# Graph-network kernel: the last thirds of two source blocks through two 64-column halves of the array

## The chip, the cores and the metric

The kernel runs on one core of a Trainium2 chip. The metric is the device time of one execution in microseconds (us). The engines are TensorE (PE, whose weight loads the profile lists apart as PEld), VectorE (DVE), ScalarE (ACT), GpSimd (POOL) and SyncE (SP).

## The reference, cut to what matters

The whole computation is an edge network over 200,000 edges and 12,500 nodes with 64 features, a layer norm, two graph layers ("SAGE") and a last layer norm. The change lies in the two graph layers, in the sum over edges that each of them begins with:

```python
def _sage_layer(x, src, dst, deg_inv, Wl, bl, Wr):
    n = x.shape[0]
    agg = jax.ops.segment_sum(x[src], dst, num_segments=n) * deg_inv
    h = agg @ Wl.T + bl + x @ Wr.T
    norm = jnp.maximum(jnp.linalg.norm(h, axis=-1, keepdims=True), EPS)
    return jax.nn.relu(h / norm)
...
h = _sage_layer(x, src, dst, deg_inv, Wl0, bl0, Wr0)
h = _sage_layer(h, src, dst, deg_inv, Wl1, bl1, Wr1)
```

`dst` is sorted. For each edge the row of its source node has to be taken, and rows with one destination have to be added.

## The kernel before, in words

Most of the kernel's time goes to the stage of the edge network ahead of the graph layers; it is not touched. What follows is the sum over edges of one graph layer, which the kernel does twice, and which is called the block stage here.

The edges are split in two sets. Most of them go a dense way. The destinations are cut into 16 superblocks (SBS), the nodes into 98 source blocks of 128 rows (BLOCKS). A step t is one source block b = t % 98 of one superblock i = t // 98, so a layer has 1568 steps. The features of a source block are held as three bf16 pieces of 64 columns each (high, middle and low part of the fp32 number), 192 columns side by side in `pieces`.

1. `rows_of(t)` (L1549 to L1559) multiplies the 0/1 matrix `at_src` by the 192 columns of the block. This places the rows of the block on 128 edge slots, in a PSUM bank of `psA`. Two steps, a pair, share a bank; there are two banks (AR = 2).
2. ScalarE casts a pair's 2 x 192 columns to bf16, into `rows16` (L1539).
3. `apply(t)` (L1561 to L1575) multiplies these rows by the 0/1 matrix `at_dst` of 512 columns, which adds each slot onto its destination. The weights are the rows; 128 columns of them hold the high and the middle piece (into `psHM`, where the high sum is in partitions 0 to 63 and the middle sum in 64 to 127). The low piece has 64 columns only, is padded with 64 columns of zeros, and goes into `psL`. Over the 98 blocks of a superblock both banks accumulate.

VectorE makes `at_src`, seven steps at a time (`sources`, L1450), and `at_dst`, one step at a time and eight steps ahead (`destinations`, L1457). At the fifth step of the next superblock it adds the superblock's sums onto `acc` in SBUF (`add_dense`, L1486): the low sum, the high sum, and the middle sum. The middle sum lies in the upper partitions, so ScalarE first copies it down into `midsum` (`middle`, L1532, after the third cast of the next superblock).

The remaining edges go an indexed way, in ten groups of 512 for each superblock (POOLG = 10). GpSimd gathers their source rows from HBM, four indirect DMAs of 128 rows to a group, 640 to a layer (L1423). VectorE makes a 0/1 matrix for a group (`compare`, L1470), TensorE multiplies the gathered rows by it (`sums`, L1577: four fp32 products, each listed by the profile as two instructions, with weights of 64 columns), and VectorE adds the result onto `acc` (`add_sums`, L1481).

The order on each engine is written out by hand. TensorE has, for each pair j, the two `rows_of` of pair j, and then the two `apply` of pair j - 1. After step TAKE[m] of a superblock (10, 19, 29, 39, 49, 59, 68, 78, 88, 98) come the `sums` of group m, which wait for the gathers (`t_gat`) and for the 0/1 matrix. VectorE stands two steps further at `add_sums` and waits there for TensorE. The gathers of GpSimd wait for VectorE to be at a certain step (`t_at`, L1421), and for the `sums` of a superblock earlier.

The weight columns and the output partition of a product decide how the array is used: with 128 weight columns as one, with 64 as two halves, the output's partitions 0 to 63 or 64 to 127 naming the half.

Of the kernel before, what the change touches and what calls it, by code (L numbers as in the profile page):

```python
# [18 lines left out]
BF16 = mybir.dt.bfloat16  # L19
# [4 lines left out]
P = 128  # L24
N = 12500
E = 200000
D = 64
# [10 lines left out]
BLOCKS = -(-N // P)  # L38
# [4 lines left out]
SPAN = 512  # L43
NA = N + SPAN
POOLG = 10
# [7 lines left out]
AR = 2  # L53
LEAD = 8
DR = 14
PW = XPCS * 64
# [22 lines left out]
def build(nc, x, src, dst, ea, W1f, b1f, W2f, b2f, W1p, b1p, W2p, b2p, Wc1, bc1, Wc2, bc2,  # L79
# [11 lines left out]
    with ctx:  # L91
# [5 lines left out]
        def tmp(name, shape, dt=F32):  # L97

            return stage[0].enter_context(nc.sbuf_tensor(name, shape, dt))
# [1236 lines left out]
            at = same.index(m)  # L1336
            return same[at - 1] - (POOLG if at == 0 else 0)

        ADDS = POOLG + 3

        for layer in range(2):
            oneh = tmp(f"oneh{layer}", [P, 4, TILES, W])
# [3 lines left out]
            laneb = tmp(f"laneb{layer}", [P, 3, RING, P], F16)  # L1346
            at_src = tmp(f"at_src{layer}", [P, 2, RING, P], BF16)
            at_dst = tmp(f"at_dst{layer}", [P, DR, SPAN], BF16)
            rows16 = tmp(f"rows16{layer}", [P, AR, 2, 4 * D], BF16)
            metaf = tmp(f"metaf{layer}", [P, BLOCKS])  # L1350
            midsum = tmp(f"midsum{layer}", [D, SPAN])
            frm = (x1, h1)[layer]
            L = f"L{layer}_"
            edge_sems.clear()
# [1 line left out]
            def lsem(name):  # L1356
                return esem(L + name)
# [9 lines left out]
            t_acc = lsem("acc")  # L1367
# [6 lines left out]
            t_at = lsem("at")  # L1374
            t_A = lsem("A")
            t_cp = lsem("cp")
            t_pad = lsem("pad")
            t_src = lsem("src")
            t_ln = [lsem(f"ln{b}") for b in range(3)]
            t_ap = lsem("ap")  # L1380
# [15 lines left out]
            with nc.Block() as block:  # L1396
# [31 lines left out]
                def _(dve):  # L1428
# [8 lines left out]
                    dve.wait_ge(t_prep, 3)  # L1437
                    dve.tensor_scalar(base[:, 0:PEG], base0[:, 0:PEG], -float(W), None, ALU.add)

                    dve.memset(rows16[:, :, :, PW:4 * D], 0.0).then_inc(t_pad, 1)  # L1440
                    for c in range(BLOCKS // XB):
                        own_b = slice(c * XB, (c + 1) * XB)
                        dve.wait_ge(t_hi, c + 1)
# [42 lines left out]
                    def add_dense(i):  # L1486
                        at = dve.value_load(base_i[0:1, SBG * i:SBG * i + 1], min_val=0, max_val=N)
                        dve.wait_ge(t_ap, BLOCKS * i + BLOCKS)
                        add_window(at, psL[i % 2][0:D, :], SPAN, i, POOLG)
                        add_window(at, psHM[i % 2][0:D, :], SPAN, i, POOLG + 1)  # L1490
                        dve.wait_ge(t_ms, i + 2)
                        add_window(at, midsum[:, :], SPAN, i, POOLG + 2)

                    places_of(0)
                    sources(0)
# [26 lines left out]
                @block.scalar  # L1522
                def _(act):
                    act.sem_inc(t_ms, 1)
                    for c in range(BLOCKS // XB):
                        own_b = slice(c * XB, (c + 1) * XB)
                        act.wait_ge(t_xf[c % 3], 16 * (c // 3 + 1))
                        act.copy(pieces[:, own_b, 0:D], xf[:, c % 3, :, :]).then_inc(t_hi, 1)
                        act.wait_ge(t_rest, c + 1)
                        act.copy(pieces[:, own_b, D:2 * D], xf[:, c % 3, :, :]).then_inc(t_mid, 1)  # L1530

                    def middle(i):  # L1532
                        act.wait_ge(t_acc, ADDS * i + ADDS)
                        act.wait_ge(t_ap, BLOCKS * i + BLOCKS)
                        act.copy(midsum[:, :], psHM[i % 2][D:2 * D, :]).then_inc(t_ms, 1)

                    for j in range(STEPS // 2):
                        act.wait_ge(t_A, 2 * j + 2)
                        act.copy(rows16[:, j % AR, :, 0:PW],  # L1539
                                 psA[j % AR][:, 0:2 * PW].rearrange("p (h k) -> p h k", h=2)).then_inc(t_cp, 1)  # L1540
                        if j % (BLOCKS // 2) == 2 and j > 2:
                            middle(j // (BLOCKS // 2) - 1)
                    middle(SBS - 1)

                @block.tensor
                def _(pe):
# [11 lines left out]
                        pe.matmul(psA[j % AR][:, (t % 2) * PW:(t % 2 + 1) * PW], at_src[:, (t // RING) % 2, t % RING, :],  # L1558
                                  pieces[:, b, :], start=True, stop=True).then_inc(t_A, 1)  # L1559

                    def apply(t):  # L1561
                        i, b = t // BLOCKS, t % BLOCKS
                        j = t // 2
                        if t % 2 == 0:
                            pe.wait_ge(t_cp, j + 1)
                        if t == 0:
                            pe.wait_ge(t_pad, 1)
                        pe.wait_ge(t_at, t + 1)
                        if b == 0 and i >= 2:
                            pe.wait_ge(t_acc, ADDS * (i - 1) + ADDS - 1)  # L1570
                            pe.wait_ge(t_ms, i)
                        pe.matmul(psHM[i % 2][:, :], rows16[:, j % AR, t % 2, 0:2 * D], at_dst[:, t % DR, :],  # L1572
                                  start=(b == 0), stop=(b == BLOCKS - 1))
                        pe.matmul(psL[i % 2][:, :], rows16[:, j % AR, t % 2, 2 * D:4 * D], at_dst[:, t % DR, :],  # L1574
                                  start=(b == 0), stop=(b == BLOCKS - 1)).then_inc(t_ap, 1)  # L1575

                    def sums(i, m):  # L1577
                        pe.wait_ge(t_one, POOLG * i + (m + 1))
# [9 lines left out]
                    for j in range(STEPS // 2 + 1):  # L1588
                        if j < STEPS // 2:
                            rows_of(2 * j)  # L1590
                            rows_of(2 * j + 1)
                        if j >= 1:
                            for t in (2 * j - 2, 2 * j - 1):
                                apply(t)
                                for m in range(POOLG):
                                    if turn(t, TAKE, m) is not None:
                                        sums(turn(t, TAKE, m), m)
# [279 lines left out]
```

## Time and profile before

| | |
|---|---|
| time, median of 3 runs | 7638.08 us (7635.99 to 7638.25) |
| profiled execution, span | 7625.5 us |
| of it, block stage of the first graph layer | 5373.2 to 6372.8, 999.6 us |
| of it, block stage of the second graph layer | 6505.9 to 7502.0, 996.1 us |
| TensorE busy in the two stages | 928.2 and 931.8 us |
| VectorE busy in them | 647.2 and 648.9 us |
| ScalarE busy in them | 384.1 and 383.6 us |
| GpSimd busy in them | 789.5 and 788.9 us |

The span is the profiled execution's own time as the trace has it, from the first to the last instruction; the median of the runs is 12.6 us above it, which is what lies around the span. In rows of the timeline the first number is the start from the beginning of the span in us, the second how long, `xN` stands for N instructions merged, and a bracket tells how long the engine was idle before and what ended that. Products are pipelined: a product's length in the profile holds its way through the array, so what one costs in a stream is read from the distance between two starts. 0.30 us of GpSimd between two gathers is listed as idle, since issuing counts as no work; the next gather starts no sooner than that.

### The profile page before, as it was taken

The numbers are of one execution on the slowest core, as the hardware profiler recorded it, in microseconds if no ns is written. First come the engines' busy times: TensorE is split into PE (matmuls) and PEld (weight loads), VectorE is DVE, ScalarE is ACT, GpSimd is POOL, SyncE is SP. The second block draws the span as 40 slices with busy tenths as digits, with TensorE's granted clock in tenths as the row PEclk, the third lists the DMA queues.
The fourth block names the chain that finished last, engine by engine and source line by source line (L and its number), as shares of the span: only waits on it lengthen the run. The fifth ranks groups of instructions, "written<-read, shape, count | busy, mean of one in ns | idle before, by whom it ended". The sixth has DMA issues, their size and how long they took to land. (4 is left out here: it accounts for less than half of the span.)

```text
span 7625.5 us, 142560 instructions
## 1 busy us (share of the span) xinstructions
PE 6712.5 (88%) x40064; PEld 5245.1 (69%) x40296; DVE 4552.1 (60%) x17372; ACT 2224.3 (29%) x4883; POOL 5904.4 (77%) x4715
## 2 busy tenths in 40 slices
PE   5888998998898998998898898989799997899995
PEld 4777877777787877877787787876455555455554
DVE  5777777777777777633333333326666664666666
ACT  2222222222222222222222222225333334333334
POOL 5888888888888888888888888874688885678876
PEclk7777777777777777767766767768899997999996
DMA  5333333333333333322222222223333334333234
GB/s 133 34 34 35 34 34 35 33 35 35 34 35 34 34 35 35 33 28 28 27 27 27 28 27 27 27 24 121 82 76 73 75 74 64 79 76 75 74 75 70
DMA packets 718022, 374.05 MB, mean 49 GB/s; under 512 B 550672, under 2 KB 668197, under 8 KB 717459
## 3 DMA queue, kind: packets, MB, share of 16 engines
q0 software_dynamic: 319648, 158.18, 20.8%
q1 hardware_dynamic: 395649, 210.89, 10.8%
q8 instruction: 121, 1.98, 0.1%
q10 hardware_dynamic: 2482, 2.00, 0.1%
q14 instruction: 122, 1.00, 0.0%
HBM read 289.60 MB, written 81.09 MB: 49 GB/s over the span
## 5 line engine op out<-in xcount | busy, mean ns | idle before, releaser
L666 POOL DMA_INDIRECT future<-sbuf,sidx x1564 | 2487.5, 1590 | 485.3 <-issue 457.9
L652 POOL DMA_INDIRECT gbuf<-in_x_dram,gidx x1564 | 1590.7, 1017 | 484.0 <-issue 469.2
L1574 PE MATMUL bank<-at_dst,rows 128*128 128x512 bf16 x3136 | 1201.6, 383 | 13.8 <-ACT rows L1539 1.3
L1572 PE MATMUL bank<-at_dst,rows 128*128 128x512 bf16 x2904 | 1115.5, 384 | 0.0
L1539 ACT CAST rows<-bank 128x384 bf16<-128x384 f32 x1568 | 749.6, 478 | 1227.6 <-PE bank L1558 1226.8
L1423 POOL DMA_INDIRECT gb<-x,nidx x640 | 789.5, 1234 | 246.8 <-issue 142.9
L1423 POOL DMA_INDIRECT gb<-h,nidx x640 | 788.9, 1233 | 239.9 <-issue 144.8
L1461 DVE TENSOR_SCALAR at_dst<-iota,metaf 128x512 bf16<-128x512 f16 x3136 | 941.2, 352 | 3.3 <-PE bank L1574 1.6
L978 PEld LDWEIGHTS bank<-w1pe,featT 96*128 96x128 f32 x3128 | 722.6, 269 | 305.8 <-issue 305.3
L979 PE MATMUL bank<-w1px,srcT 65*128 65x128 f32 x3128 | 815.7, 354 | 0.0
L978 PE MATMUL bank<-w1pe,featT 96*128 96x128 f32 x3128 | 815.7, 354 | 0.0
L961 PE MATMUL bank<-ident,gbuf 128*64 128x128 f32 x1564 | 295.1, 322 | 476.8 <-DMA gbuf<-in_x_dram,gidx 476.6
L979 PEld LDWEIGHTS bank<-w1px,srcT 65*128 65x128 f32 x3128 | 681.0, 268 | 0.0
L971 PE MATMUL bank<-featT,wwin 97*128 97x512 f32 x782 | 623.0, 890 | 0.0
L919 PE MATMUL bank<-msg,equal 128*128 128x64 f32 x3128 | 612.1, 359 | 0.0
L1558 PEld LDWEIGHTS bank<-wide,at_src 128*128 128x128 bf16 x3136 | 296.4, 99 | 422.5 <-DVE at_src L1454 72.4
L1558 PE MATMUL bank<-wide,at_src 128*128 128x192 bf16 x3136 | 522.0, 249 | 71.2 <-DVE at_src L1454 71.2
L919 PEld LDWEIGHTS bank<-msg,equal 128*128 128x128 f32 x3128 | 547.6, 264 | 36.5
L961 PEld LDWEIGHTS bank<-ident,gbuf 128*64 128x64 f32 x1564 | 162.3, 125 | 567.4 <-issue 558.6
L885 PE MATMUL bank<-comb,hid 128*128 128x64 f32 x3128 | 550.0, 335 | 0.0
L831 DVE TENSOR_TENSOR hid<-hid,bank 128x512 f32<-128x512 f32 x391 | 265.9, 680 | 430.0 <-ACT hid L866 429.8
L885 PEld LDWEIGHTS bank<-comb,hid 128*128 128x128 f32 x3128 | 517.1, 250 | 2.6
(260 smaller groups left out, 11113.6 us busy)
## 6 DMA issues: line engine op xcount, KB each, us to landing
laneb<-lanes SPq DMA_DIRECT2D x448, 224.0 KB
gbuf<-in_x_dram,gidx POOLq DMA_INDIRECT x1564
comb<-in_edge_attr_dram SPq DMA_DIRECT2D x391, 64.0 KB
future<-sbuf,sidx POOLq DMA_INDIRECT x1564, 3.2
blkb<-blkrow SPq DMA_DIRECT2D x240, 98.0 KB
future<-zero POOLq DMA_DIRECT2D x16, 800.0 KB, 17.9
fut<-future SPq DMA_DIRECT2D x100, 125.0 KB
gb<-x,nidx POOLq DMA_INDIRECT x644, 2.9
```

Source lines behind the costliest of these rows:

```text
L652: pool.indirect_dma_start(out=gbuf[:, b, q, :], out_offset=None, in_=x[:, :], in_offset=bass.IndirectOffsetOnAxis(ap=gidx[:, b, q:q + 1], ...
L666: pool.indirect_dma_start(out=future[q][:, :], out_offset=bass.IndirectOffsetOnAxis(ap=sidx[:, b, q:q + 1], axis=0), in_=sbuf[:, b, q, :], ...
L885: pe.matmul(psS[:, 0:W], hidp[:, b, q * P:(q + 1) * P], comb[:, b, q, 0:W], start=(q == 0), stop=(q == TILES - 1))
L919: last = pe.matmul(psD[:, q * D:(q + 1) * D], equal[:, b, q, :], msg[:, b, q, :], start=True, stop=True)
L978: pe.matmul(psP[:, tile], featT[0:W + DE, b, tile], w1pe[:, :], start=True, stop=False)
L979: last = pe.matmul(psP[:, tile], srcT[:, b, tile], w1px[:, :], start=False, stop=True)
L1423: pool.indirect_dma_start(out=gb1[:, m, q, :], out_offset=None, in_=frm[:, :], in_offset=bass.IndirectOffsetOnAxis(ap=nidx[:, i % 2, m, q: ...
L1461: dve.tensor_scalar(at_dst[:, t % DR, :], iota16[:, :], metaf[:, b:b + 1], None, ALU.is_equal).then_inc(t_at, 1)
L1539: act.copy(rows16[:, j % AR, :, 0:PW], psA[j % AR][:, 0:2 * PW].rearrange("p (h k) -> p h k", h=2)).then_inc(t_cp, 1)
L1558: pe.matmul(psA[j % AR][:, (t % 2) * PW:(t % 2 + 1) * PW], at_src[:, (t // RING) % 2, t % RING, :], pieces[:, b, :], start=True, stop=True ...
L1572: pe.matmul(psHM[i % 2][:, :], rows16[:, j % AR, t % 2, 0:2 * D], at_dst[:, t % DR, :], start=(b == 0), stop=(b == BLOCKS - 1))
L1574: pe.matmul(psL[i % 2][:, :], rows16[:, j % AR, t % 2, 2 * D:4 * D], at_dst[:, t % DR, :], start=(b == 0), stop=(b == BLOCKS - 1)).then_in ...
```

## The change

Of each pair, the two products of the low piece, padded to 128 weight columns, become two products of 64 weight columns. The first writes `psL` in partitions 0 to 63, the second in partitions 64 to 127, so they use different halves of the array; both move 512 columns as before. The sum of the low piece is then in two parts, of even and of odd steps. `middle` copies the upper part down too (the buffer `midsum` becomes `upper`, for two), and `add_dense` has a fourth addition. `apply` takes a pair: first the two products of 128 columns, then the two of 64. The columns of zeros, their `memset` and its semaphore are gone. Where TAKE is even, `sums` comes after the pair and no longer between its two steps.

```diff
-        ADDS = POOLG + 3
+        ADDS = POOLG + 4
...
-            rows16 = tmp(f"rows16{layer}", [P, AR, 2, 4 * D], BF16)
+            rows16 = tmp(f"rows16{layer}", [P, AR, 2, PW], BF16)
...
-            midsum = tmp(f"midsum{layer}", [D, SPAN])
+            upper = tmp(f"upper{layer}", [D, 2, SPAN])
...
-                    dve.memset(rows16[:, :, :, PW:4 * D], 0.0).then_inc(t_pad, 1)
...
-                        add_window(at, midsum[:, :], SPAN, i, POOLG + 2)
+                        add_window(at, upper[:, 0, :], SPAN, i, POOLG + 2)
+                        add_window(at, upper[:, 1, :], SPAN, i, POOLG + 3)
...
-                        act.copy(midsum[:, :], psHM[i % 2][D:2 * D, :]).then_inc(t_ms, 1)
+                        act.copy(upper[:, 0, :], psHM[i % 2][D:2 * D, :])
+                        act.copy(upper[:, 1, :], psL[i % 2][D:2 * D, :]).then_inc(t_ms, 1)
...
-                    def apply(t):
-                        i, b = t // BLOCKS, t % BLOCKS
-                        j = t // 2
-                        if t % 2 == 0:
-                            pe.wait_ge(t_cp, j + 1)
-                        if t == 0:
-                            pe.wait_ge(t_pad, 1)
-                        pe.wait_ge(t_at, t + 1)
-                        if b == 0 and i >= 2:
-                            pe.wait_ge(t_acc, ADDS * (i - 1) + ADDS - 1)
-                            pe.wait_ge(t_ms, i)
-                        pe.matmul(psHM[i % 2][:, :], rows16[:, j % AR, t % 2, 0:2 * D], at_dst[:, t % DR, :],
-                                  start=(b == 0), stop=(b == BLOCKS - 1))
-                        pe.matmul(psL[i % 2][:, :], rows16[:, j % AR, t % 2, 2 * D:4 * D], at_dst[:, t % DR, :],
-                                  start=(b == 0), stop=(b == BLOCKS - 1)).then_inc(t_ap, 1)
+                    def apply(j):
+                        i = 2 * j // BLOCKS
+                        pe.wait_ge(t_cp, j + 1)
+                        for t in (2 * j, 2 * j + 1):
+                            b = t % BLOCKS
+                            pe.wait_ge(t_at, t + 1)
+                            if b == 0 and i >= 2:
+                                pe.wait_ge(t_acc, ADDS * (i - 1) + ADDS - 2)
+                                pe.wait_ge(t_ms, i)
+                            pe.matmul(psHM[i % 2][:, :], rows16[:, j % AR, t % 2, 0:2 * D], at_dst[:, t % DR, :],
+                                      start=(b == 0), stop=(b == BLOCKS - 1))
+                        for t in (2 * j, 2 * j + 1):
+                            b, half = t % BLOCKS, t % 2
+                            pe.matmul(psL[i % 2][half * D:(half + 1) * D, :], rows16[:, j % AR, half, 2 * D:3 * D],
+                                      at_dst[:, t % DR, :], start=(b < 2), stop=(b >= BLOCKS - 2)).then_inc(t_ap, 1)
...
                         if j >= 1:
+                            apply(j - 1)
                             for t in (2 * j - 2, 2 * j - 1):
-                                apply(t)
                                 for m in range(POOLG):
```

On TensorE, at the first two sets of `sums` of the first superblock (L1558 is `rows_of`, L1572 the high and middle piece, L1574 the low piece, L1584 `sums`), before:

```order
L1574 MATMUL bank<-at_dst,rows 128x512
L1584 MATMUL bank<-oneh,gb 64x64 x4
L1558 MATMUL bank<-wide,at_src 128x192 x2
L1572 MATMUL bank<-at_dst,rows 128x512
L1574 MATMUL bank<-at_dst,rows 128x512
L1572 MATMUL bank<-at_dst,rows 128x512
L1574 MATMUL bank<-at_dst,rows 128x512
L1558 MATMUL bank<-wide,at_src 128x192 x2
```

The same place of the changed kernel, where the high and middle piece are L1570 and the low piece is still L1574:

```order
L1570 MATMUL bank<-at_dst,rows 128x512 x2
L1574 MATMUL bank<-at_dst,rows 64x512 x2
L1584 MATMUL bank<-oneh,gb 64x64 x4
L1558 MATMUL bank<-wide,at_src 128x192 x2
L1570 MATMUL bank<-at_dst,rows 128x512 x2
L1574 MATMUL bank<-at_dst,rows 64x512 x2
L1558 MATMUL bank<-wide,at_src 128x192 x2
```

The products of a pair are grouped by their number of weight columns: 128 for the `rows_of` and L1570, 64 for L1574. `sums`, with 64 as well, now follows on products of 64.

On VectorE, the end of a superblock, before (L1479 is `add_window`, L1461 `destinations`, L1472 `compare`):

```order
L1461 TENSOR_SCALAR at_dst<-iota,metaf 128x512 x2
L1487 TENSOR_LOAD base_i
L1487 ISA x2
L1479 ISA
L1479 TENSOR_TENSOR acc<-acc,bank 64x512 x2
L1479 TENSOR_TENSOR acc<-acc,midsum 64x512
L1472 TENSOR_TENSOR oneh<-window,rel 128x256
```

And in the changed kernel, where these lines are L1477, L1459, L1485 and L1470:

```order
L1459 TENSOR_SCALAR at_dst<-iota,metaf 128x512 x2
L1485 TENSOR_LOAD base_i
L1485 ISA x2
L1477 ISA
L1477 TENSOR_TENSOR acc<-acc,bank 64x512 x2
L1477 TENSOR_TENSOR acc<-acc,upper 64x512 x2
L1470 TENSOR_TENSOR oneh<-window,rel 128x256
```

One addition of 64 x 512 has joined the three; what follows it on VectorE is as it was. GpSimd and SyncE issue what they did, in the same order.

## Rows read from the trace of the kernel before

**Rows 1.** The two block stages: us, busy us by engine, clock, DMA.

```profile
5373.20:6372.80 999.60, 928.18 (x5861) 513.27 (x5977) 647.19 (x2185) 384.14 (x800) 789.49 (x640) 0.99 0.34 73
6505.90:7502.00 996.10, 931.82 (x5860) 515.69 (x5976) 648.86 (x2185) 383.55 (x799) 788.91 (x640) 0.98 0.34 73
```

**Rows 2.** Costliest groups: line, count | busy us, mean ns | idle before.

```profile
L1423 POOL DMA_INDIRECT gb<-x,nidx x640 | 789.5, 1234 | 246.8 <-issue 142.9
L1574 PE MATMUL bank<-at_dst,rows 128*128 128x512 bf16 x3136 | 1201.6, 383 | 13.8 <-ACT rows L1539 1.3
```

**Rows 3.** Who TensorE waited for, 5373 to 7500: us in total, times, longest.

```profile
PE bank L1584 <- DMA gb<-x,nidx: 64.0, 59, 3.9
PE bank L1584 <- DMA gb<-h,nidx: 57.2, 41, 3.2
```

**Rows 4.** Line 1423, one layer: ns min/median/max, first and last start.

```profile
L1423 POOL DMA_INDIRECT gb<-x,nidx x640: 947/952/3919, 5374.3 to 6365.7; - x160
```

**Rows 5.** Timeline, TensorE, a pair of steps: start us, us, what.

```profile
5957.05 0.33 PE L1558 MATMUL bank<-wide,at_src 128*128 128x192 bf16 x2
5957.22 0.38 PE L1572 MATMUL bank<-at_dst,rows 128*128 128x512 bf16 x1
5957.43 0.38 PE L1574 MATMUL bank<-at_dst,rows 128*128 128x512 bf16 x1
5957.65 0.38 PE L1572 MATMUL bank<-at_dst,rows 128*128 128x512 bf16 x1
5957.86 0.38 PE L1574 MATMUL bank<-at_dst,rows 128*128 128x512 bf16 x1
5958.08 0.33 PE L1558 MATMUL bank<-wide,at_src 128*128 128x192 bf16 x2
```

**Rows 6.** Timeline, TensorE, indexed sums between two pairs.

```profile
5960.95 0.38 PE L1574 MATMUL bank<-at_dst,rows 128*128 128x512 bf16 x1
5961.26 0.68 PE L1584 MATMUL bank<-oneh,gb 128*64 128x64 f32 x8
5961.87 0.34 PE L1558 MATMUL bank<-wide,at_src 128*128 128x192 bf16 x2
```

**Rows 7.** TensorE, that set from its second instruction; its last alone.

```profile
5961.36 0.57 PE L1584 MATMUL bank<-oneh,gb 128*64 128x64 f32 x7
5961.72 0.22 PE L1584 MATMUL bank<-oneh,gb 128*64 128x64 f32 x1
```

**Rows 8.** Timeline, a weight load beside the products of Rows 5.

```profile
5957.22 0.10 PEld L1574 LDWEIGHTS bank<-at_dst,rows 128*128 128x128 bf16 x1
```

**Rows 9.** Timeline, VectorE and GpSimd, a long gather.

```profile
5531.18 0.21 DVE L1479 TENSOR_TENSOR acc<-acc,bank 64x64 f32 x1 [1.37 <-PE bank L1584]
5531.32 0.60 DVE L1461 TENSOR_SCALAR at_dst<-iota,metaf 128x512 bf16<-128x512 f16 x2
5533.07 1.65 DVE L1461 TENSOR_SCALAR at_dst<-iota,metaf 128x512 bf16<-128x512 f16 x6
5531.67 3.61 POOL L1423 DMA_INDIRECT gb<-x,nidx  x1 [0.31 <-issue]
5535.59 0.95 POOL L1423 DMA_INDIRECT gb<-x,nidx  x1 [0.30 <-issue]
```

**Rows 10.** Who VectorE waited for, 5373 to 7500.

```profile
DVE acc L1479 <- PE bank L1584: 602.5, 287, 5.5
DVE at_src L1454 <- PE bank L1558: 75.3, 149, 2.2
```

**Rows 11.** Timeline, ScalarE, at the end of a superblock.

```profile
5500.02 0.58 ACT L1535 COPY midsum<-bank 64x512 f32<-64x512 f32 x1
5500.63 0.48 ACT L1539 CAST rows<-bank 128x384 bf16<-128x384 f32 x1
```

**Rows 12.** Timeline, TensorE, at the same place.

```profile
5501.21 0.33 PE L1558 MATMUL bank<-wide,at_src 128*128 128x192 bf16 x2
```

**Rows 13.** VectorE's wide additions, by form, 5373 to 7500.

```profile
L1479 DVE TENSOR_TENSOR acc<-acc,midsum 64x512 f32 x31 | 21.8, 703 | 3.2
```

## What the change does to the time, predicted before it was run

> **What bounds the kernel now.** The change touches only the two block stages, so I first cut these out of the table by stretches. They take 999.6 and 996.1 us, at a granted clock of 0.99 and 0.98, which is practically the 2.4 GHz level [rows 1]. TensorE is busy for 93% of them and looks like the bound. But its busy time is a sum of pipelined lengths, and GpSimd's share of 79% leaves something out: between two gathers lies 0.30 us of issuing that counts as idle. So the second view is the groups: 640 gathers a layer, 1.234 us on average [rows 2]. With 0.305 between them (the 0.30 or 0.31 that stands before each in the timeline [rows 9]) they make 640 x 1.539 = 985 us. The first gather starts at 5374.3, the last at 6365.7 and ends about one us later [rows 4]: 992 us. GpSimd thus has some 7 us of real leisure in a layer. It is the bound, and TensorE shows it: 100 times it waits in front of `sums` for a gather to land, 64.0 and 57.2 us a layer [rows 3].
>
> Now TensorE's own need. A pair goes from 5957.05 to 5958.08, that is 1.03 us, of which the two `rows_of` take 0.17 and each of the four products 0.215 [rows 5]. A set of `sums` takes 0.70 us: the last product of the pair starts at 5960.95 and would be followed at 5961.165, and the next `rows_of` starts at 5961.87 [rows 6]. So a layer is 784 x 1.03 + 160 x 0.70 = 808 + 112 = 920 us, and with 64 of waiting and some 15 at both ends we are at the 999.6.
>
> Why are gathers 1.234 us on average, when their median is 0.952? The longest takes 3.9 [rows 4]. The timeline shows one of 3.61 us: it starts at 5531.67, just as VectorE begins an uninterrupted run (5531.18 to 5534.72) and ends 0.56 us after that run [rows 9]. So a gather can be held until VectorE pauses. That costs 640 x (1.234 - 0.952) = 180 us a layer. VectorE's runs start when it gets the result of `sums` (602.5 us of waiting, 287 times), and are broken where `at_src` must wait for `rows_of` (75.3 us, 149 times) [rows 10].
>
> **The switch between 128 and 64 columns.** The low piece goes to 64 weight columns in the middle of a stream of 128, and `sums` already does that in the kernel before. Its eight instructions start at 5961.26, 0.095 us after the product before it would have been through. The second starts at 5961.36, 0.10 later, the last at 5961.72: six intervals of 0.058 [rows 6, 7]. The first interval is longer than the others by about 0.045 us; I take this for a weight load that nothing hides. From the last start, 0.058 for its own work and 0.095 until the `rows_of` at 5961.87. A visit to 64 columns thus costs 0.095 + 0.045 + 0.095 = 0.235 us beside its work, and of the 0.70 us only 0.465 is work.
>
> **The change on TensorE.** Two products of 0.215 (0.43) go out of a pair. In come the visit (0.235), the second half's start after the first (I take the 0.058 at which products with 64 weight columns follow each other [rows 7]) and one stream of 0.215, if the halves work side by side: 0.508. A pair grows by 0.08 to 1.11 us. `sums` now follows on 64 columns, so its way in is free, and its way out is the one already counted with the pair: 0.465 in place of 0.70. Layer: 784 x 0.08 = +63, 160 x 0.235 = -38, so +25 us, 945 in place of 920. No row shows two products in different halves. The bounds: second half started at once and the load hidden, a pair of 1.03 - 0.43 + 0.095 + 0.215 + 0.095 = 1.005, so -20 - 38 = -58 us a layer; no overlap at all, a pair of 1.03 + 0.235 = 1.265, +184 - 38 = +146.
>
> In the trace, the load for the next product begins while the one before is under way in the same rows and columns: the load of 5957.22 starts with the product of 5957.22, whose successor starts at 5957.43 [rows 5, 8]. The Trainium skill ("TensorE: Matmul & The Clock Gate", Part 3) says that weight loads overlap with products in flight only when they are for other rows of the array. By that rule the second half, with the same 128 rows, would be loaded after the first product, and the sum would go to the upper bound; this case's trace does not bear it out for products of 128 columns. The same part puts the start of a further tile at about 4 ns after the one before. By that, an estimate, a pair would be 1.055 us and a layer -18 us; no row here shows it.
>
> **What of it reaches the end.** TensorE stands behind GpSimd. Between two of its waits lie 3.2 sets (320 sets, 100 waits), and in these it falls back by 3.2 x 25 / 160 = 0.5 us against before; the wait it then meets is 1.2 us on average (121.2 / 100). So most of the lateness is taken out of waits. I let 15% through, for the waits under 0.5 us: 8 us over both layers. If that cover is gone, it costs 2 x 25 = 50.
>
> **ScalarE and VectorE.** A second copy of 0.58 us stands between the third and the fourth cast of a superblock. The copy of 5500.02 already ends as the next cast starts, 5500.63 [rows 11]; with two it starts at 5501.21. It then ends at 5501.69, and its products are due 0.17 after the `rows_of` of 5501.21, at 5501.38 [rows 12]. TensorE loses 0.31 us, 30 times: 9 us, of which the same 15% gets through, 1 us. Behind the copies only casts are queued, and the next finds its leisure again. The fourth addition is 0.70 us [rows 13] on an engine with a third of its time free, beside TensorE's products, for which `at_dst` lies eight steps (4 us) ahead. The last superblock of a layer has no cover: 0.58 + 0.70, twice, 2.6 us. The `memset`, once a layer and before any product, is nothing. The gathers' place does not move, the semaphores of `at_dst` come half a pair later with a slack of five steps.
>
> Sum: 8 + 1 + 3 = +12 us on the profiled execution's 7625.5, and as much on the median, since what lies around the span (12.6 us) is not touched: 7650 us.
>
> **The rivals.**
> 1. *The runs of VectorE get shorter.* If the later `rows_of` of a pair break more runs (149 now), held gathers come free sooner. If a quarter of the 180 us goes, GpSimd needs 940 a layer and TensorE with 945 plus ends and half its waits, about 975, decides: -23 a layer, 7638 - 46 = 7592. For it speaks that such waits of `at_src` exist, against it that a gather freed early may meet the second part of the run.
> 2. *TensorE's lateness goes through whole.* Each run of VectorE begins with a `sums`; where TensorE is late the run is late, and the next gather can meet it at a worse time, so the holding grows with it. Place: in front of `add_sums`. Price: 50 + 9 + 3 and a tenth more holding (2 x 18 = 36 at most, I take half): +80, 7718. It decides from a set's cycle (five pairs and `sums`: 5.55 + 0.465 = 6.0) close to GpSimd's 992 / 160 = 6.2; we are near.
> 3. *The halves work one after the other.* TensorE needs 920 + 146 = 1066, more than GpSimd; with the ends 1081 against 998 on average: +83 a layer, +166 with what else is added 7810. For it: no row shows the overlap.
> 4. *The halves overlap at once* (pair of 1.005, 862 us a layer). TensorE waits more and GpSimd's 985 stay: at most 7 us a layer less, 7630. That the change does make TensorE faster and nobody gains is this case.
>
> **How the numbers follow.** Chances: forecast 0.36, first rival 0.20, second 0.18, third 0.12, fourth 0.14. What can be told from no change is 0.2%, 15 us. Of the forecast's own spread (7620 to 7680, since a tenth of the holding is 36 us either way) 0.06 is faster, 0.19 the same, 0.11 slower; of the fourth, 0.04 faster and 0.10 the same. Faster 0.20 + 0.06 + 0.04 = 0.30, the same 0.29, slower 0.11 + 0.18 + 0.12 = 0.41. Range: from 7575, which leaves out the lower end of the first rival, to 7780, which leaves out most of the third; about 0.18 lies outside.
>
> **What the profile after would show.** Right: L1574 with 64 weight columns, its second start about 0.06 to 0.1 us behind the first; a pair of 1.11 us; `sums` starting right behind the last L1574; gathers of about 1.23 us on average still end to end, and TensorE's waits for them fewer than 121 us. Wrong: second L1574 0.2 us or more behind the first (third rival); a mean gather under 1.17 (first) or over 1.27 with waits gone (second); a pair near 1.0 with much more waiting (fourth).

## The result, and the profile after

The change makes the kernel 0.4% faster: 7616.02 us (median of 13 runs) against 7645.78 us (13 runs of the kernel before on the same chip), ratio 0.9959 with a 95% interval of 0.9947 to 0.9971. The forecast was 7650 us, 12 us more than the 7638 us of the kernel before as it stood then; measured against the 7645.78 us above, the change takes 30 us off. The direction was wrong.

The two block stages of the changed kernel, with the columns of [rows 1]:

```profile
5390.30:6354.00 963.70, 903.03 (x5862) 392.74 (x5979) 657.30 (x2200) 391.41 (x816) 749.05 (x640) 0.99 0.36 76
6488.10:7467.00 978.90, 909.47 (x5866) 395.29 (x5982) 661.65 (x2200) 390.73 (x815) 756.67 (x640) 0.98 0.35 74
```

They are 36 and 17 us shorter. All of the gain is here, since the stages ahead took 17 us more in this execution (the block stage starts at 5390.3, not at 5373.2), which they also did in a second trace of the kernel before. The traced execution took 7591 us (its span is 7589.7), which is 25 us less than the median of the changed kernel, so these stages are shorter than usual; by its span, the one traced for the kernel before was a quick one too. In every run that has both, the time is 1.7 to 2.5 us above the span. The 12.6 us that the part ahead of the result calls what lies around the span are thus for the most part the difference between two executions.

TensorE, one pair, against [rows 5] (L1570 is the high and middle piece, L1574 the low one), and a set of `sums` that needed no wait, against [rows 6]:

```profile
5960.14 0.34 PE L1558 MATMUL bank<-wide,at_src 128*128 128x192 bf16 x2
5960.31 0.59 PE L1570 MATMUL bank<-at_dst,rows 128*128 128x512 bf16 x2
5960.84 0.41 PE L1574 MATMUL bank<-at_dst,rows 128*64 128x512 bf16 x2
5961.18 0.34 PE L1558 MATMUL bank<-wide,at_src 128*128 128x192 bf16 x2
...
5963.95 0.41 PE L1574 MATMUL bank<-at_dst,rows 128*64 128x512 bf16 x2
5964.20 0.63 PE L1584 MATMUL bank<-oneh,gb 128*64 128x64 f32 x8
5964.76 0.34 PE L1558 MATMUL bank<-wide,at_src 128*128 128x192 bf16 x2
```

Two products of 512 columns span 0.41 us together, and one alone takes 403 ns in the median: they run side by side, the second starting 3 ns after the first (median of 1568 pairs). From 5960.84 to the next `rows_of` are 0.34 us, where 0.215 is the stream. A pair takes 1.04 us. From the L1574 at 5963.95 to the next `rows_of` are 0.81 us with `sums` and 0.34 without, so `sums` costs 0.47 us in place of 0.70. The pair itself has gained nothing: what the second half saves, the two switches take back. All that TensorE gains is in `sums`, which no longer pays the switches by itself.

GpSimd and the waits for it, against [rows 2, 3]:

```profile
L1422 POOL DMA_INDIRECT gb<-h,nidx x640 | 756.7, 1182 | 254.6 <-issue 128.3
L1422 POOL DMA_INDIRECT gb<-x,nidx x640 | 749.1, 1170 | 252.4 <-issue 127.5
```

```profile
PE bank L1584 <- DMA gb<-h,nidx: 60.1, 51, 3.2
PE bank L1584 <- DMA gb<-x,nidx: 51.0, 53, 2.8
```

A gather takes 1.170 and 1.182 us on average where it took 1.234 and 1.233, which is 41 and 33 us a layer. TensorE waits for gathers as long as before (111 us in place of 121). From the start of the first gather to the end of the last, GpSimd idles 202.9 and 199.1 us before and 208.5 and 213.9 us now, most of it the 0.305 us between two gathers (195 us a layer). So the stages got shorter by 53 us because the gathers got shorter by 74, while GpSimd idles 20 us more, which the profile puts down to waits for VectorE's `at_dst`. The question for the experiments is why a gather takes less.

### The profile page after: what moved, and what is told of

It reads as the page before. It is cut to its first block and busy times, and to the rows that moved or that the text cites. A ratio compares the mean times of both kernels' runs of the same rounds, so it can differ in the third digit from the quotient of the medians.

```text
span 7589.7 us, 142618 instructions
## 1 busy us (share of the span) xinstructions
PE 6683.2 (88%) x40064; PEld 5019.1 (66%) x40296; DVE 4581.9 (60%) x17402; ACT 2239.6 (30%) x4915; POOL 5844.7 (77%) x4715
## 5 line engine op out<-in xcount | busy, mean ns | idle before, releaser
L1422 POOL DMA_INDIRECT gb<-h,nidx x640 | 756.7, 1182 | 254.6 <-issue 128.3
L1459 DVE TENSOR_SCALAR at_dst<-iota,metaf 128x512 bf16<-128x512 f16 x3136 | 947.7, 353 | 5.3 <-PE bank L1574 4.1
L1422 POOL DMA_INDIRECT gb<-x,nidx x640 | 749.1, 1170 | 252.4 <-issue 127.5
L1570 PE MATMUL bank<-at_dst,rows 128*128 128x512 bf16 x2904 | 893.6, 383 | 17.8 <-ACT rows L1539 3.8
L1574 PE MATMUL bank<-at_dst,rows 128*64 128x512 bf16 x3136 | 642.1, 406 | 0.0
L1574 PEld LDWEIGHTS bank<-at_dst,rows 128*64 128x64 bf16 x3136 | 172.2, 107 | 674.6 <-issue 674.6
L1558 PE MATMUL bank<-wide,at_src 128*128 128x192 bf16 x3136 | 536.6, 253 | 71.1 <-DVE at_src L1452 71.1
```

The lines of the kernel that those rows point to most:

```text
L1422: pool.indirect_dma_start(out=gb1[:, m, q, :], out_offset=None, in_=frm[:, :], in_offset=bass.IndirectOffsetOnAxis(ap=nidx[:, i % 2, m, q: ...
L1459: dve.tensor_scalar(at_dst[:, t % DR, :], iota16[:, :], metaf[:, b:b + 1], None, ALU.is_equal).then_inc(t_at, 1)
L1574: pe.matmul(psL[i % 2][half * D:(half + 1) * D, :], rows16[:, j % AR, half, 2 * D:3 * D], at_dst[:, t % DR, :], start=(b < 2), stop=(b >= ...
```

## The experiments

All ratios are against the kernel before on the same chip, with 95% intervals. "Stage" is, for each layer, the time from the start of the first `rows_of` to the end of the last as the trace has it. It is 997 and 995 us for the kernel before, 961 and 977 for the changed one. "Holding" is what gathers take above their median of 0.952 us; a "run" of VectorE is a stretch of its instructions without a pause.

| kernel | ratio | stages, us | mean gather, ns | waits for gathers, both layers, us |
|---|---|---|---|---|
| before | 1 | 997, 995 | 1234, 1233 | 121 |
| before, second trace | | 990, 989 | 1224, 1220 | 110 |
| changed | 0.9959 | 961, 977 | 1170, 1182 | 111 |
| order only (1) | 0.9965 | 980, 986 | 1200, 1203 | 87 |
| sums later (2) | 0.9998 | 993, 999 | 1231, 1231 | 108 |
| signals later (3) | 0.9965 | 980, 984 | 1200, 1202 | 85 |
| add_sums a step later (4) | 0.9921 | 951, 961 | 1158, 1164 | 61 |
| one half (5) | 1.0165 | 1060, 1059 | 1199, 1209 | 7 |
| no gathers (6) | | 894, 893 | | |
| no low piece (7) | | 1057, 1060 | 1325, 1335 | 608 |
| two pairs to a visit (8) | 1.0159 | 1048, 1056 | 1316, 1321 | 256 |
| before, pauses (9) | 0.9832 | 931, 929 | 979, 981 | 15 |
| changed, pauses (10) | 0.9801 | 918, 916 | 981, 983 | 16 |
| two pairs, pauses (11) | 0.9810 | 923, 926 | 977, 988 | 21 |

The second trace of the kernel before shows how much two traces of one kernel can differ: 7 us of a stage and 13 ns of a gather.

> The kernel before once more, for a second trace of it. If holding is set by the order of the program and not by chance, mean gather is again 1.22 to 1.25 us and the stages are within 5 us of 997 and 995; if it drifts from execution to execution, they differ by as much as the kernels do.

It gave 1.224 and 1.220 us and stages of 990 and 989: the mean is the same within 14 ns in two executions and looks like a trait of the program; the stages lie slightly outside the 5 us that I had given them.

**1. Order only.** Per pair first both products of 128 for the high and middle piece, then both for the low piece, still padded to 128 columns; `sums` behind the pair.

```diff
+                    def apply(j):
...
+                            pe.matmul(psHM[i % 2][:, :], rows16[:, j % AR, t % 2, 0:2 * D], at_dst[:, t % DR, :], ...)
+                        for t in (2 * j, 2 * j + 1):
+                            pe.matmul(psL[i % 2][:, :], rows16[:, j % AR, t % 2, 2 * D:4 * D], at_dst[:, t % DR, :],
+                                      ...).then_inc(t_ap, 1)
```

> The kernel before with nothing but the changed order: per pair first both products of the high and middle piece, then both of the low piece, still padded to 128 columns, and sums behind the pair. Theory 'TensorE' (the gain is TensorE's own time, 784 x 1.04 + 160 x 0.46 = 889 us a layer in place of 920, and its waits for gathers stay near 60 us a layer): a pair stays 1.03 us, sums 0.70 us, the block stages stay within 10 us of 997 and 995, ratio 0.998 to 1.002. Theory 'order' (what gained is that sums and the semaphores of at_dst moved against the gathers): mean gather falls from 1.234 towards 1.17 us, stages near 961 and 977, ratio near 0.996.

Ratio 0.9965 (0.9951 to 0.9980), the same as the whole change within the intervals, without a single product of 64 columns in the pairs. Theory "order" holds for the time: the new order alone brings what the whole change brings, and the halves add at most what the intervals leave open. The stages (980, 986) and the mean gather (1.200 and 1.203 us) lie between those of the kernel before and of the changed kernel. But the traced execution here took 7624 us, 9 more than its kernel's median, and that of the changed kernel 25 less than its own; that alone makes up the 28 us by which the stages differ.

**2 and 3. Which part of the order.** In the kernel before, first only `sums` behind the pair:

```diff
-                                apply(t)
+                            apply(2 * j - 2)
+                            apply(2 * j - 1)
```

> The kernel before with sums behind the pair where it stood between its two steps (five sets of ten come two products, 0.43 us, later); the products of a pair stay in their old order. If that is what gains in the changed order: mean gather near 1.20 us, ratio 0.9965 as with the whole changed order. If it is the order of the products within the pair (and with it the later semaphores of at_dst): 1.234 us and ratio 1.000. TensorE's own need is the same in all three.

Ratio 0.9998 (0.9987 to 1.0009): nothing. Then in addition both signals that `at_dst` is used after the pair's last product, the products in their old order:

```diff
-                                  start=(b == 0), stop=(b == BLOCKS - 1)).then_inc(t_ap, 1)
+                                         start=(b == 0), stop=(b == BLOCKS - 1))
+                        if t % 2 == 1:
+                            last.then_inc(t_ap, 2)
```

> The kernel before with sums behind the pair and with both signals of a pair that at_dst is used (t_ap) given after its last product; the products stay in their old order. If the later signals are what lets VectorE's runs meet the gathers better, mean gather near 1.20 us and ratio 0.9965, as with the whole changed order. If it is the order of the products itself, or an accident of the phase, 1.23 us and 1.000, as with sums alone later.

Ratio 0.9965 (0.9952 to 0.9979), mean gather 1.200 and 1.202 us. So a delay of two products (0.43 us) in every second of these signals, for which hardly anyone waits, carries as much as the whole change. In experiment 1 the same signal comes one product later (0.215 us). In the changed kernel, worked out from the distances above, the first signal of a pair comes about 0.31 us later and the second about 0.12 us earlier. That its part is the same there is inferred: no run has the halves with the old signals. VectorE waits for it at `at_dst` 13 times for 4.6 us here and 6 times for 1.8 us in experiment 2.

```profile
L1423 POOL DMA_INDIRECT gb<-x,nidx x640 | 788.1, 1231 | 244.9 <-issue 137.8 <-DVE at_dst L1461 106.5 <-PE bank L1584 0.6
L1423 POOL DMA_INDIRECT gb<-h,nidx x640 | 787.6, 1231 | 246.2 <-issue 138.4 <-DVE at_dst L1461 107.8
```

```profile
L1423 POOL DMA_INDIRECT gb<-h,nidx x640 | 769.5, 1202 | 250.1 <-issue 139.1 <-DVE at_dst L1461 110.9
L1423 POOL DMA_INDIRECT gb<-x,nidx x640 | 768.0, 1200 | 251.0 <-issue 140.1 <-DVE at_dst L1461 110.6 <-PE bank L1586 0.3
```

The first two rows are the gathers of experiment 2, the others those of experiment 3.

**4. Any shift.** If holding depends on where a run of VectorE begins against the gathers, a shift with no other meaning must move it too: `ADDED = [at + 3 for at in TAKE]` in place of `at + 2`.

> The kernel before with add_sums one step of VectorE later (ADDED = TAKE + 3), so that each run of VectorE begins one at_dst later in its own work; TensorE and GpSimd have the same orders. Theory 'phase' (how long gathers are held depends on where in its 1.257 us the next gather stands when a run begins, so any shift changes it): mean gather leaves 1.220 to 1.234 us by more than 0.02 either way, and the ratio leaves 0.998 to 1.002. If holding belongs to the number and length of the runs alone, both stay.

Ratio 0.9921 (0.9906 to 0.9936), more than the change itself, with mean gathers of 1.158 and 1.164 us. These are the numbers that theory "phase" named, and a shift without any other meaning moves the time more than the change does. But VectorE's runs are also broken more often now (`at_src` waits for `rows_of` 254 times for 165.8 us, not 149 times for 75.3), so this run does not tell a better phase from shorter runs.

The phase can be read from the traces directly. For each of the 320 additions of `sums`, with which a run of VectorE begins, I took the distance from the start of the last gather, and what the gathers from that one to the next run took above 0.952 us:

| run begins after a gather's start | before | sums later | signals later | changed |
|---|---|---|---|---|
| 0 to 0.40 us | 121 runs, 1.15 us | 122, 1.04 | 130, 0.85 | 74, 1.22 |
| 0.40 to 0.70 us | 46, 0.63 | 56, 0.45 | 66, 0.38 | 81, 0.45 |
| 0.70 to 1.13 us | 92, 1.42 | 84, 1.69 | 74, 1.52 | 85, 1.34 |
| 1.13 to 1.26 us | 34, 0.49 | 24, 0.12 | 12, 0.15 | 45, 0.35 |
| later (in a held gather) | 27, 2.96 | 34, 2.98 | 38, 3.16 | 33, 2.09 |

A gather that one run holds into the next is counted for both, so the products of the table add up to more than the holding (395 us for the kernel before, whose gathers were held 360 in both layers). The changed kernel has more of its runs in the cheap second and fourth row, 126 where there were 80. At the prices of the kernel before, its mix of places would save 19 of the 70 us that lie between the two columns; the rest is that a run costs less at nearly the same place, most of all in the last row (2.09 for 2.96). From "sums later" to "signals later" the mix saves nothing (78 runs in the cheap rows, where there were 80), and the 28 us between them are all in the prices. So where a run begins is a part of it at best, and "phase" in this sense is not shown to be the cause.

**5. One half.** The changed kernel, both products of the low piece into partitions 0 to 63:

```diff
-                            pe.matmul(psL[i % 2][half * D:(half + 1) * D, :], ...
+                            pe.matmul(psL[i % 2][0:D, :], ...
```

> The changed kernel with both products of 64 columns in the lower half, and so without the second copy and the fourth addition. If it is the overlap of the halves that pays, the second product starts 0.215 us after the first and not 0.004: a pair of 1.255 us, TensorE's need 784 x 1.255 + 160 x 0.46 = 1058 us a layer, stages 1075 to 1090, ratio to the kernel before about 1.022, with hardly any waiting for gathers. If products of 64 columns overlap also in one half, the pair stays at 1.04 and the ratio at 0.996.

Ratio 1.0165 (1.0145 to 1.0184), stages 1060 and 1059. The two products of 64 now follow one another (the first row is `rows_of`, the last is `sums`):

```profile
5699.98 0.34 PE L1556 MATMUL bank<-wide,at_src 128*128 128x192 bf16 x2
5700.16 0.59 PE L1568 MATMUL bank<-at_dst,rows 128*128 128x512 bf16 x2
5700.68 0.62 PE L1572 MATMUL bank<-at_dst,rows 128*64 128x512 bf16 x2
5701.14 0.63 PE L1582 MATMUL bank<-oneh,gb 128*64 128x64 f32 x8
```

0.62 us for the two (L1572) where it was 0.41; `sums` begins 0.46 us after the first of them, two streams of 0.215 and little more. Here TensorE is the bound: it waits 7 us for gathers in both layers together. Its own need of 1058 us was right; that ends and waits would add 15 was too much, and so was the ratio of 1.022. The gathers are held longer than in the changed kernel (1.199 and 1.209 us), but GpSimd idles 288 and 281 us between them, so the holding sets no time here.

**6. No gathers.** The changed kernel, the groups summed from zeros.

> The changed kernel without the gathers of the block stages (left out; the groups are summed from zeros). TensorE's own need: 784 pairs x 1.04 + 160 x 0.46 + some 15 at the ends = 904 us a layer under both theories, if nothing else holds TensorE. Theory 'TensorE': the gathers cost the changed kernel what its waits are, 961 - 904 = 57 and 977 - 904 = 73 us. If VectorE or ScalarE were a bound, the stage would stay above 930.

```profile
5388.00:6281.80 893.80, 885.20 (x5853) 390.23 (x5970) 634.76 (x2200) 390.20 (x813) 0.00 (x0) 1.00 0.19 58
```

Stages 894 and 893 us. So TensorE's own need is 890 us with little at the ends (I had expected 904 with them), the gathers cost the changed kernel 68 and 84 us, and neither VectorE nor ScalarE is in the way.

**7. No low piece.** TensorE relieved of 0.43 us a pair.

> The kernel before without the products of the low piece (left out; the high sum is added once more in place of the low sum, so that VectorE's work stays). A pair falls from 1.03 to 0.60 us, TensorE's need to 784 x 0.60 + 160 x 0.70 = 582 us a layer, so TensorE always waits for GpSimd. Theory 'holding is a constant of VectorE's runs' (about 180 us a layer, as predicted): the stages fall only to about 985 us, mean gather stays at 1.23 us. Theory 'drift' (holding comes from the gathers drifting against VectorE's runs, because TensorE's cycle of 5.86 us is longer than the gathers' free 5.03; where TensorE always waits, the run starts at a fixed place after a gather): mean gather near 0.97 to 1.05 us, stages 820 to 880 us.

Slower: one run, 7778.64 us, stages 1057 and 1060 us. Both theories fall on the size, and "drift" on the direction. The gathers, the waits for them, the two stages with the columns of [rows 1], and the granted clock of the whole execution (for the kernel before, its last 13 slices are 8899997999996):

```profile
L1423 POOL DMA_INDIRECT gb<-h,nidx x640 | 854.1, 1335 | 240.5 <-issue 149.3 <-DVE at_dst L1461 91.2
```

```profile
PE bank L1582 <- DMA gb<-x,nidx: 305.4, 115, 6.0
```

```profile
5399.00:6456.00 1057.00, 732.50 (x4326) 397.38 (x4406) 640.42 (x2185) 382.05 (x799) 848.26 (x640) 0.86 0.32 69
6591.70:7651.60 1059.90, 737.51 (x4325) 399.77 (x4406) 638.21 (x2185) 382.03 (x798) 854.12 (x640) 0.85 0.32 69
PEclk7777767767777777766666767767888886888886
```

A gather takes 1.33 us, and 640 x (1.33 + 0.305) = 1046 us is all but 11 to 14 us of the stage. With about 340 us a layer less to do on TensorE (784 pairs by 0.43 us) the stage is 60 us or more longer than in the kernel before. The lower clock is no rival: the gathers stand end to end, while TensorE waits 305 us a layer. GpSimd sets the time here. Why its gathers are held longer (239 to 245 us a layer) is not shown.

**8. Two pairs to a visit.** The changed kernel, with four `rows_of`, four products of 128 and four of 64 in turn, the rows in four buffers:

```diff
+                    for k in range(STEPS // 4 + 1):
+                        if k < STEPS // 4:
+                            for t in range(4 * k, 4 * k + 4):
+                                rows_of(t)
+                        if k >= 1:
+                            apply(k - 1)
```

> The changed kernel with two pairs to a visit, without the pause. TensorE needs 807 us a layer and not 889. Theory 'holding' (GpSimd sets the time): the gathers are held as before by VectorE's runs, 140 to 240 us a layer, so the stages stay between 950 and 1060 us and the ratio between 0.99 and 1.02, although TensorE has 82 us a layer less to do. Theory 'TensorE': stages near 880 us, ratio 0.975.

Ratio 1.0159 (1.0144 to 1.0175), gathers of 1.316 and 1.321 us. Holding is 233 and 236 us a layer and the stages are 1048 and 1056 us, inside the ranges of theory "holding". The switches are saved as expected, from `rows_of` to `rows_of` 1.85 us for two pairs (0.925 each), and the kernel is slower. TensorE also waits some 100 us more for `at_src` than in the other kernels, but the gathers stand end to end (640 x (1.316 + 0.305) = 1037 us), so it is they that set the time:

```profile
5700.74 0.51 PE L1559 MATMUL bank<-wide,at_src 128*128 128x192 bf16 x4
5701.08 1.03 PE L1572 MATMUL bank<-at_dst,rows 128*128 128x512 bf16 x4
5702.04 0.62 PE L1576 MATMUL bank<-at_dst,rows 128*64 128x512 bf16 x4
5702.59 0.50 PE L1559 MATMUL bank<-wide,at_src 128*128 128x192 bf16 x4
```

**9 and 10. Pauses.** If gathers are held by unbroken runs, breaking the runs frees them. VectorE waits, at every second step, for its own `at_dst` of the step before:

```diff
                         b = t % BLOCKS
+                        if t % 2 == 0 and t > 0:
+                            dve.wait_ge(t_at, t)
```

> The kernel before; at every second step VectorE waits, before it makes at_dst, until its own at_dst of the step before is written, so that its runs are broken every two steps. Theory 'holding' (GpSimd sets the stage's time, and a gather is held until VectorE pauses): mean gather falls from 1.234 to 1.00-1.08 us, GpSimd needs 640 x 1.35 = 865 us, TensorE's own 920 us and the ends decide: stages 940 to 960 us, ratio 0.985 to 0.990. Theory 'TensorE' (the gathers' holding follows from TensorE's rate and costs nothing by itself): stages stay at 990 to 1000, ratio 1.000 or above, since VectorE has more to do.

> The changed kernel with the same pause of VectorE at every second step. Theory 'holding': mean gather 1.00-1.08 us, so TensorE decides, whose own need with the ends is the 893 us that the stage took without gathers: stages 905 to 930 us, ratio 0.975 to 0.982, and now the 64-column halves are worth their 28 us a layer against the kernel before with pauses. Theory 'TensorE': 961 to 980 us, ratio near 0.996.

The kernel before with pauses: 7522.5 us, ratio 0.9832 (0.9815 to 0.9848). The changed kernel with pauses: 7500.7 us, ratio 0.9801 (0.9785 to 0.9818). Both beat both kernels. The gathers of the changed kernel with pauses, and a run of VectorE that holds none for long (against [rows 9]):

```profile
L1422 POOL DMA_INDIRECT gb<-h,nidx x640 | 629.4, 983 | 320.2 <-DVE at_dst L1461 222.6 <-issue 69.0 <-PE bank L1586 28.7
```

```profile
5701.79 0.59 DVE L1452 TENSOR_SCALAR at_src<-laneb,lane 128x896 bf16<-128x896 f16 x1
5702.30 2.25 DVE L1461 TENSOR_SCALAR at_dst<-iota,metaf 128x512 bf16<-128x512 f16 x6
```

```profile
5700.77 1.40 POOL L1422 DMA_INDIRECT gb<-x,nidx  x1 [0.30 <-DVE at_dst L1461]
5702.47 0.98 POOL L1422 DMA_INDIRECT gb<-x,nidx  x1 [0.30 <-issue]
5703.76 0.95 POOL L1422 DMA_INDIRECT gb<-x,nidx  x1 [0.30 <-issue]
```

Six `at_dst` take 2.25 us here where six took 1.65, and the mean gather falls to 0.98 us: holding is gone, 20 us a layer of once 180. Theory "holding" holds. The first ratio is a little better than expected, the second within its range, and the mean gather of both lies below the 1.00 us expected at least. Gathers now wait for others 84 to 103 us a layer beyond the 0.305 us each, and TensorE is close to its own need (stages of 931 and 929 us for 920, and of 918 and 916 us for 890). Here TensorE's shorter need shows in the time: 7500.7 against 7522.5 us with pauses in both (medians of five runs each, from 7483.1 to 7508.4 and from 7501.9 to 7529.3), 13 us a stage of the 31 by which TensorE's need fell. That this is the halves' part follows from TensorE being the bound; the new order without the halves was not run with pauses. Of the other 18 us a stage TensorE spends some 9 waiting for `at_src` (89.9 us in both layers, where it was 71.0) and 4 behind the two copies of ScalarE (see below); the rest is not explained.

**11. Both.** Two pairs to a visit, with pauses.

> The changed kernel with VectorE's pause at every second step and with two pairs to a visit: four rows_of, four products of 128 columns, four of 64 (two after each other in each half), so that the two switches are paid once for two pairs. A pair falls from 1.04 to 1.04 - 0.21 / 2 = 0.935 us, TensorE's own need from 889 to 784 x 0.935 + 160 x 0.46 = 807 us a layer, as much as the gathers' free 640 x 1.257 = 805. Theory 'holding' (with the pause gathers are held little, about 0.98 + 0.305 us each = 822 us): stages 840 to 880 us in place of 918 and 916, ratio about 0.965 to 0.972. If VectorE's place at add_sums, up to three steps further back, costs more than that, the stages stay above 900.

7494.38 us, ratio 0.981 (0.9796 to 0.9823), not told apart from experiment 10. The stages stayed above 900, as the last sentence of the expectation allowed for, but the place that it named is not what the trace shows: VectorE is late with `at_src`, which TensorE takes in larger portions now. The row holds 71 us at the starts of the stages, as in the other kernels, and 158 us that are new:

```profile
PE bank L1561 <- DVE at_src L1453: 229.3, 115, 35.6
```

## Why the prediction was wrong

- *What bounds the kernel.* Right: GpSimd sets the stages' time. In experiments 7 and 8 TensorE has less to do and the stages are longer; in 9 and 10 the gathers are freed and the stages shorter.
- *The cost of a visit to 64 columns.* The two switches were read right: 0.095 in, and out 0.34 - 0.215 = 0.12 where I had 0.095. The step that failed is the second half's start: I took 0.058 us after the first and a weight load of 0.045 that nothing hides, and neither is there. A pair is 1.04 us, not 1.11. TensorE's need fell by 920 - 890 = 30 us a layer; I had it rise by 25. This is the term of the sum that was mis-sized. The sentence of the Trainium skill by which weight loads overlap with products in flight only for other rows of the array ("TensorE: Matmul & The Clock Gate", Part 3) does not hold here as it stands: the load of the second half starts 2 ns after the first half's product, for the same 128 rows, and the products ran together. The figure of about 4 ns between the starts of two tiles, in the same part of that page of the Trainium skill, agrees with the trace's 3 ns and with the 0.41 us for both.
- *What of it reaches the end.* I let 15% of TensorE's lateness through. No run tests that share, since TensorE did not get later. Had I sized the pair rightly I would have forecast the fourth rival, 7630 us, and would still have missed the cause.
- *"The gathers' place does not move, the semaphores of at_dst come half a pair later with a slack of five steps."* This is the step that failed for the direction. I costed the later signals at nothing because nobody is late by them. With `sums` later, which is worth nothing by itself, they give 0.9965, where the whole change gives 0.9959. What they change is how long gathers are held: 181 us a layer before, 159 and 160 with the later signals, 140 and 147 in the trace of the changed kernel. I had written that a tenth of the holding is 36 us either way, and then treated it as spread and not as the term that the change moves.
- *Sums later.* It has no term in the prediction, and it is nothing (0.9998).
- *The first rival* (runs of VectorE get shorter) has the right quantity and the wrong way there: `at_src` waits for `rows_of` 84 times for 33.4 us, fewer than the 149 of [rows 10]. *The third* is excluded by experiment 5. *The second* did not happen; a set's cycle in it has 4.9 pairs, not five, so the 6.0 us there should be 5.9.
- *ScalarE.* The loss at the end of a superblock is close to what was worked out: the cast comes after two copies, and TensorE is late for it. At all 30 places the pair takes 1.30 us from `rows_of` to `rows_of` (in the rows below from 5993.09 to 5994.40), where other pairs take 1.04, and 1.03 at the same places in the kernel before. That is 0.26 us, 30 times, 8 us in both layers; I had 0.31 and 9. The bracket of 0.31 us below is not that loss: the record of the pair's first L1570 is missing from the trace, and the bracket counts across it.

```profile
5991.90 0.58 ACT L1534 COPY upper<-bank 64x512 f32<-64x512 f32 x1
5992.38 0.58 ACT L1535 COPY upper<-bank 64x512 f32<-64x512 f32 x1
```

```profile
5993.09 0.34 PE L1558 MATMUL bank<-wide,at_src 128*128 128x192 bf16 x2
5993.75 0.38 PE L1570 MATMUL bank<-at_dst,rows 128*128 128x512 bf16 x1 [0.31 <-ACT rows L1539]
5994.06 0.41 PE L1574 MATMUL bank<-at_dst,rows 128*64 128x512 bf16 x2
5994.40 0.34 PE L1558 MATMUL bank<-wide,at_src 128*128 128x192 bf16 x2
```

What stays open: how the later signals come to shorten the gathers. The waits of `at_dst` for them are 13 in experiment 3, 9 in the changed kernel and 4 in experiment 1, with the same effect on the time, so it is not these alone; and the table in experiment 4 does not put it down to where the runs begin. Open too is whether the halves add anything of their own without the pauses.

## What to carry to other kernels

Where one engine's operations are held by another's unbroken runs, as GpSimd's gathers are here, read that holding as a term of its own (mean against median of the held operation, times its count), and reckon with it moving at a change of timing that makes nobody late (a later signal moved the kernel by 0.35% here, `sums` moved alone by nothing); a gain or loss of half a per cent may then say nothing about the change that came with it. Break the runs first (here 1.7% on the kernel before and, by the two ratios, 1.6% on the changed one, for one wait at every second step), and judge the change on that kernel. Before putting two products into the array's halves, count the switches: there and back between 128 and 64 columns costs about 0.2 us here, as much as the product of 512 columns that a pair saves. The pair gained nothing (1.04 us for 1.03); what TensorE gained, it gained because `sums` stands behind products of 64 columns now (0.47 us for 0.70).

## What the runs showed of the hardware

- Two bf16 products of 128 x 512 with 64 weight columns each, in different halves of the array, take 0.41 us together and in the same half 0.62; one alone takes 0.40.
- A switch from 128 to 64 weight columns took 0.095 us beyond the stream of the product before it, the switch back 0.095 us after `sums` and 0.12 us after a pair of 512 columns.
- Relieving TensorE made the kernel slower: with the low piece left out, the mean gather rose from 1.234 to 1.33 us, and TensorE's mean granted clock in the stage fell from 0.99 to 0.86 as it waited 305 us a layer for gathers.
- A wait of VectorE for its own result, 784 times a layer, added 24 ns to the mean of `at_dst` (352 to 376 ns) and took 255 and 252 ns off the mean of a layer's 640 gathers.
